# Casting the rounded parts of the activations on VectorE instead of ScalarE beside a scan

**Profiler page.** How to read it: one execution, slowest core, us unless ns; L and a number is a source line. 1 busy time by engine, 2 the same in 40 slices (tenths; PEclk the granted TensorE clock), 3 DMA queues, 4 the chain that set the end, 5 groups by cost and what they waited for, 6 DMA issues and landing times.

```text
span 717.9 us, 10211 instructions
## 1 busy us (share of the span) xinstructions
PE 670.8 (93%) x2897; PEld 451.9 (63%) x2897; DVE 515.0 (72%) x1628; ACT 448.6 (62%) x1186; POOL 324.6 (45%) x306
## 2 busy tenths in 40 slices
PE   2799898899999999999999999999999999999997
PEld 1477676677666656566665566556756566777774
DVE  2488989486948686859696967777586867586653
ACT  3466533566656767665767667667667674666673
POOL 1646584526363626252535343443425252626242
PEclk9899999999999999999999999999999999999999
DMA  4652210919291919192655648291909393749490
GB/s 142 161 135 71 75 45 16 211 31 207 50 218 35 217 24 212 31 193 57 144 108 122 127 97 168 60 190 42 213 12 195 68 192 72 171 102 206 93 214 23
DMA packets 54113, 85.24 MB, mean 119 GB/s; under 512 B 6693, under 2 KB 15529, under 8 KB 53929
## 3 DMA queue, kind: packets, MB, share of 16 engines
q1 hardware_dynamic: 53768, 83.09, 54.1%
q10 hardware_dynamic: 288, 1.51, 0.6%
HBM read 76.18 MB, written 4.19 MB: 112 GB/s over the span
## 4 chain that ended last, share of the span: by engine, by line
PE 55%; DVE 25%; ACT 10%; issue 6%; POOL 3%; DMA 1%; POOLq 0%; DVEq 0%; ACTq 0%
PE bank L978 12%; DVE hid L775 6%; PE bank L994 6%; PE bank L995 6%; PE bank L996 6%; PE bank L899 5%; DVE u L799 5%; PE bank L975 3%; ACT st L656 3%; PE bank L924 3%; PE bank L969 3%; PE bank L915 3%; ACT bank L640 3%; PE bank L970 2%; POOL hid_lo L570 2%
## 5 line engine op out<-in xcount | busy, mean ns | idle before, releaser
L570 POOL TENSOR_TENSOR hid_lo<-hid,hid_hi 128x512 fp32r<-128x512 f32 x112 | 144.0, 1286 | 312.8 <-ACT hid_hi L650 299.7
L640 ACT ACTIVATE bank<-bank,b 128x512 f32<-128x512 f32 x256 | 166.9, 652 | 70.6 <-PE bank L996 68.9
L775 DVE TENSOR_TENSOR hid<-bank,spread 128x512 f32<-128x512 f32 x256 | 174.7, 683 | 47.3 <-PE bank L975 27.5
L978 PE MATMUL bank<-hid,w 128*128 128x512 f32 x366 | 186.6, 592 | 0.0
L994 PE MATMUL bank<-xh,w1l 128*128 128x512 f32 x320 | 178.2, 557 | 1.3 <-DVE hid L775 1.3
L656 ACT ACTIVATE st<-u 128x2 f32<-128x2 f32 x512 | 104.2, 203 | 104.3 <-DVE u L799 103.4
L799 DVE SCALAR_TENSOR_TENSOR u<-st,aexp,bank 128x2 f32<-128x2 f32 x512 | 107.5, 210 | 85.5 <-ACT st L656 85.3
L995 PE MATMUL bank<-xl,w1h 128*128 128x512 f32 x320 | 126.6, 395 | 0.0
L996 PE MATMUL bank<-xh,w1h 128*128 128x512 f32 x320 | 126.1, 394 | 0.0
L994 PEld LDWEIGHTS bank<-xh,w1l 128*128 128x128 f32 x320 | 60.5, 189 | 39.3 <-issue 18.6
L650 ACT CAST hid_hi<-hid 128x512 fp32r<-128x512 f32 x137 | 83.2, 608 | 1.0 <-DVE hid L775 0.8
(11 more groups left out here) (101 smaller groups left out, 888.4 us busy)
## 6 DMA issues: line engine op xcount, KB each, us to landing
spread<-gates SPq DMA_DIRECT2D x256, 256.0 KB, 9.2
turned<-raw SPq DMA_DIRECT2D x32, 128.0 KB, 2.4
w<-W SPq DMA_DIRECT2D x10, 256.0 KB, 3.5
res<-X SPq DMA_DIRECT2D x8, 256.0 KB, 5.5
gates<-gateT SPq DMA_DIRECT2D x16, 128.0 KB, 2.2
gateT<-gates SPq DMA_DIRECT2D x16, 128.0 KB, 6.2
out<-res SPq DMA_DIRECT2D x8, 256.0 KB, 9.5
rope<-ropes ACTq DMA_DIRECT2D x1, 1024.0 KB, 5.4
```

Of the source, the lines that this page charges most:

```text
L570: nc.gpsimd.tensor_tensor(hid_lo[:, n % NPB], hid[:, n % NSB], hid_hi[:, n % NPB].bitcast(F32), ALU.subtract).then_inc(lo_pool, 1)
L640: nc.scalar.activation(act_out, hid_ps[n % NHP][:], ACT.Silu, bias=b1[:, j:j + 1]).then_inc(silu_ready, 1)
L775: nc.vector.tensor_tensor(hid[:, n % NSB], hid_ps[n % NHP][:], spread[:, r // GC % NGB, r % GC], ALU.mult).then_inc(gated_ready, 1)
L978: nc.tensor.matmul(y[:], w2[:, cols], hid[:, n % NSB], start=(j == 0), stop=(j == NH - 1)).then_inc(used, 1)
```

**Old kernel.**

| what | value |
|---|---|
| median of 3 runs | 719.02 us (718.26 to 720.33) |
| profiled execution, its own time | 719.86 us |
| span of the profile | 717.9 us |
| TensorE (PE) busy | 670.8 us, 93% |
| VectorE (DVE) busy | 515.0 us, 72% |
| ScalarE (ACT) busy | 448.6 us, 62% |
| GpSimd (POOL) busy | 324.6 us, 45% |
| 137 casts `hid_hi<-hid` on ScalarE (L650) | 83.2 us, 608 ns each |
| 112 subtractions `hid_lo` on GpSimd (L570) | 144.0 us, 1286 ns each |

**Computes.**

```python
x = x + attention(layernorm(x))
x = x + ffn(layernorm(x))
x = x + scan(layernorm(x))
x = x + ffn(layernorm(x))

def ffn(x):                      # 64 experts of width 32, 8 chosen per token, and 2 shared ones of width 256
    probs = softmax(x @ router_w + router_b)
    tw, ti = top_k(probs, 8); tw = tw / sum(tw)
    for e in range(64):
        acc += sum(where(ti == e, tw, 0))[:, None] * (silu(x @ w1[e] + b1[e]) @ w2[e] + b2[e])
    return acc + sum over s of (silu(x @ sw1[s] + sb1[s]) @ sw2[s] + sb2[s])

def scan(x):                     # 512 steps in sequence, state of 32
    Bu, Du = x @ B_w.T + B_b, x @ D_w.T + D_b
    for t in range(512):
        state = tanh(state * exp(A) + Bu[:, t]); states[:, t] = state
    return states @ C_w.T + C_b + Du
```

**Change tried.** For the tiles that are split in jobs beside the scan (`BUSY[q]`), the cast to `hid_hi` is made by VectorE, as `tensor_scalar` with multiplication by 1.0 and addition of 0.0, directly after the gating of the slot, and a scan step follows it. In the other jobs ScalarE casts as before. The one semaphore `hi_ready` becomes two, one for each casting engine, and `wait_high` counts only the jobs of the same kind.

```diff
@@ -335,7 +335,7 @@
         hid_done = sem("hid_done")
         silu_ready = sem("silu_ready")
         gated_ready = sem("gated_ready")
-        hi_ready = sem("hi_ready")
+        hi_ready = [sem("hi_scalar"), sem("hi_vector")]
         lo_dve = sem("lo_dve")
         lo_pool = sem("lo_pool")
         used = sem("used")
@@ -380,6 +380,11 @@
         def ln(i, n):
 
             return i if i < 2 else 2 + n % 2
+
+        def wait_high(eng, q, j):
+
+            done = [a if BUSY[i] == BUSY[q] else () for i, a in enumerate(SPLIT)]
+            eng.wait_ge(hi_ready[BUSY[q]], nth(done, q, j))
 
         def behind(s, lag):
 
@@ -566,7 +571,7 @@
                 for q, j in behind(s, HI_LAG):
                     if j in LO_POOL[q]:
                         n = q * NH + j
-                        pool.wait_ge(hi_ready, nth(SPLIT, q, j))
+                        wait_high(pool, q, j)
                         nc.gpsimd.tensor_tensor(hid_lo[:, n % NPB], hid[:, n % NSB], hid_hi[:, n % NPB].bitcast(F32),
                                                 ALU.subtract).then_inc(lo_pool, 1)
 
@@ -642,12 +647,12 @@
 
             def high_part(s):
                 for q, j in behind(s, HI_LAG):
-                    if j in SPLIT[q]:
+                    if j in SPLIT[q] and not BUSY[q]:
                         n = q * NH + j
                         if n >= NPB:
                             act.wait_ge(used, n - NPB + 1)
                         wait_hidden(act, q, j)
-                        nc.scalar.copy(hid_hi[:, n % NPB], hid[:, n % NSB]).then_inc(hi_ready, 1)
+                        nc.scalar.copy(hid_hi[:, n % NPB], hid[:, n % NSB]).then_inc(hi_ready[0], 1)
                         return True
                 return False
 
@@ -778,10 +783,18 @@
                 return False
 
             def low_part(s):
+                for q, j in behind(s, HI_LAG):
+                    if j in SPLIT[q] and BUSY[q]:
+                        n = q * NH + j
+                        if n >= NPB:
+                            dve.wait_ge(used, n - NPB + 1)
+                        wait_hidden(dve, q, j)
+                        nc.vector.tensor_scalar(hid_hi[:, n % NPB], hid[:, n % NSB], 1.0, 0.0, ALU.mult, ALU.add).then_inc(hi_ready[1], 1)
+                        return True
                 for q, j in behind(s, LO_LAG):
                     if j in LO_DVE[q]:
                         n = q * NH + j
-                        dve.wait_ge(hi_ready, nth(SPLIT, q, j))
+                        wait_high(dve, q, j)
                         nc.vector.tensor_tensor(hid_lo[:, n % NPB], hid[:, n % NSB], hid_hi[:, n % NPB].bitcast(F32),
                                                 ALU.subtract).then_inc(lo_dve, 1)
                         return True
@@ -965,7 +978,7 @@
                     nc.tensor.matmul(y[:], b2hl[0:NE], gate_lo[:], start=False, stop=False)
                 if j in SPLIT[q]:
                     high, low = hid_hi[:, n % NPB], hid_lo[:, n % NPB]
-                    pe.wait_ge(hi_ready, nth(SPLIT, q, j))
+                    wait_high(pe, q, j)
                     nc.tensor.matmul(y[:], w2l[:, cols], high, start=(j == 0), stop=False)
                     nc.tensor.matmul(y[:], w2h[:, cols], high, start=False, stop=False)
                     if j in LO_POOL[q]:
```

**Estimate beforehand.** The prediction took TensorE, close to its limit beside the scan, to bound most of the stage. Of 7 us saved in the scan's loop (0.09 times 77) it counted 3 to 4 net: 715.5 us, range 708 to 724.

**Outcome.** New time over old: 1.0077, so slower.

The changed kernel takes 724.47 us (median of 4 runs, 724.23 to 725.79), the kernel before 719.54 us in the same comparison; the ratio is 1.0077, with a 95% interval of 1.006 to 1.0095. It is 0.8% slower, and the time lies just above the forecast range.

A forecast was written before the change was run, and what follows sets the result against it.

The forecast's parts named there:

- the forecast range: Whole kernel: predicted 708 to 724 us around 715.5; faster by over 0.3% 0.48, within 0.3% 0.26, slower 0.26.
- the gain the prediction counted on: Whole kernel: 3 to 4 us net, out of 7 us saved in the scan's loop.
- TensorE is close to the limit beside the scan: Eleven jobs beside the scan: TensorE loses 1.4 to 3.7 us in 60, so about 16 us can be returned.
- A round of the scan with the cast: Scan's VectorE-ScalarE ping-pong: moving the cast shortens a round from about 0.80 to 0.71 us, 0.09 saved 77 times.
- The 500: Cast on VectorE: 512 elements taken as 500 ns, between 390 and 780, from a 390 ns row for 256.
- 7 us of a shorter loop: Scan loop beside the eleven jobs: 0.09 us saved per round, times 77 casts, is 7 us.
- GpSimd starts sooner: Jobs beside the scan: cast no longer behind a later slot's silu, so part of 5.3 us of waits should go.
- The added work on VectorE: VectorE beside the scan: 38 us more, on 49.38 of 60 busy; gated tiles and normalised blocks come half a microsecond later.
- 3 to 4 us net of the 7: Whole kernel: as TensorE limits most of the stage, only 3 to 4 of the loop's 7 us count.
- The strongest way to the other side: VectorE becomes last engine: 0.65 us casts add 5 us, block waits some 3; about 726 us; slower by over 0.3%: 0.26.

**Why the prediction was wrong.**

The main cause: moving the cast to VectorE makes VectorE itself the one that sets GpSimd's subtraction `hid_lo` off, immediately ahead of VectorE's own subtraction for `xl` (the low part of the next job's input). Both read two tensors from SBUF, and they hardly ran at once: `xl` took up to 1.80 us instead of 0.68, in the stretch in which VectorE is full. With these two neighbours swapped and all else of the change kept, the kernel took 718.03 us instead of 724.47, and it was level with the kernel before (ratio 0.9987, 0.9973 to 1.0001). Job by job, only the six jobs whose `xl` was held up were slower than with the swap, by 0.5 to 1.2 us each. With only the 11 of the 77 casts moved that stand right ahead of `xl`, the kernel took 726.41 us. The second cause is that the gain the prediction counted on isn't there: with the clash gone, the change only breaks even.

Point by point:

- **TensorE is close to the limit beside the scan, and only its waits can be won or lost.** Right. It has 671 us of work in both kernels, and all but 0.8 of the 6.1 us of added span are waits.
- **A round of the scan with the cast takes 0.71 us instead of 0.80, since the cast costs about 500 ns on VectorE against 605 on ScalarE.** The cast was even shorter, 431 ns. The 500 came from a row of 390 ns for an operation on 256 elements, and that row was a mean of unlike parts: 14 of its 16 took 0.28 to 0.29 us, and two took 1.34 and 0.90 us, as each had begun while GpSimd was in a subtraction or a product of two tensors. The clash stood in the trace of the kernel before, in this row. The Trainium skill, page "VectorE: DVE Perf Modes", section "The perf-mode tier table", says that `tensor_scalar` on fp32 in SBUF runs in a 2x mode and `tensor_tensor` at 1x; the trace agrees roughly, 420 ns (median) against 683 for the same 128x512. The rounds moved more than forecast, too. Across a cast on ScalarE one tanh followed another in 0.68 us before (median of 66); across a cast on VectorE one step of the scan followed another in 0.48 after, where the shortest of all rounds took 0.47. The cast on VectorE fits almost whole into its wait for the tanh. Yet from its first step to its last the scan took 364.3 us before, 370.5 after, and 364.7 with the two neighbours swapped. So the step from a shorter round to 7 us of a shorter loop failed: none of it reached the end. The program gives the scan 8 steps in 3 slots, so a shorter round need not end a slot sooner; that this is the reason is argued and not shown.
- **GpSimd starts sooner, and part of the waits for it goes.** This is the main step that failed, as it was counted as a gain only. The first half is true: TensorE's waits for `hid_lo` fell from 5.3 to 3.4 us. But an operation that starts sooner runs beside other neighbours. Before, ScalarE's cast ran beside `xl` and GpSimd followed when `xl` was over; after, GpSimd started 0.02 to 0.87 us ahead of it in six of the eleven jobs beside the scan. That was worth 6.4 us (724.47 against 718.03), and the forecast had no term for it.
- **The added work on VectorE delays what it hands on, and TensorE's limit leaves 3 to 4 us net of the 7.** The sign of the load was right and its size too small. 77 dummy casts on VectorE alone, 34 us, cost 5.9 us (ratio 1.0082). With the two neighbours swapped, so without the clash, ScalarE's relief and GpSimd's earlier start pay that back: 718.03 against 724.4 is 6.4 us. The net is near nothing, not 3 to 4 us. How those 6.4 us divide between relief and earlier start was not tried. Another run hints that the load counts most where VectorE is fullest: with the 11 casts ahead of `xl` back on ScalarE the kernel took 716.4 us, 1.6 us less than with the swap, though these two differ by no more than their uncertainty.
- **The strongest way to the other side: the cost is slower casts (0.65 us) and longer waits for normalised blocks.** Neither came: 431 ns, and 7.1 us of those waits instead of 7.7. The wait that grew was that of the first product for gated tiles, from 1.0 to 6.6 us.

As a sum, each by its ratio to the kernel before: +5.9 us for dummy casts on VectorE, -6.8 from there to real casts without the clash, +6.5 for the clash make 5.6 us with rounding, where the change measured 5.5 by its ratio and 4.9 by the medians. The sum has to come out, as each term is the difference of two neighbouring kernels; it orders the effects and proves nothing. Each term is uncertain by about 2 us.

**What to carry to other kernels.**

When an operation changes engines, list not only its cost at both ends but whom it releases and what stands next in the new engine's program. Here the change of engine moved another engine's start by half a microsecond, into a clash. A clash of VectorE and GpSimd over SBUF hides in the duration of instructions that the diff doesn't name, so compare the mean and the longest of every untouched group before and after, and look at the timeline where one has grown. A mean far above its median, as in the row that the cost of the cast was taken from (390 against 286 ns), can be a sign of such a clash before anything is changed. The cure can be as small as a swap of two neighbours, or leaving one of seven tiles where it was; with that the change was worth 0.34% (ratio 0.9966) instead of costing 0.77%.

**What the runs showed beside that.**

- `xl` and GpSimd's `hid_lo` excluded each other almost fully and in both orders: the second took its own time plus the rest of the first, less 0.12 to 0.14 us (1.77 us for VectorE in place of 0.68, 1.82 for GpSimd in place of 1.27). A one-source `tensor_scalar` was held up likewise: `den`, 0.28 us alone, to 1.38 us, and the dummy cast, 0.42 us alone, to 1.05.
- VectorE's gating, with one input in PSUM and one in SBUF, showed no such thing: 683 ns before, 684 after, over 256 of them, and none took over 694.
- After a wait of 2.0 us of TensorE for the normalised blocks its granted clock was 0.81 on average over the next 9 us, so that it ran at 1.2 instead of 2.4 GHz for part of them (a product of 512 columns took 0.63 us there, and 0.40 at the full clock). That was in the kernel with `xl` one slot later; the changed kernel, whose waits there lasted 1.5 us at most, kept 1.00 in the 60 us windows from 180 us to the end.
